# Maxima passes of four heads, a spread far score, and ranks by kind of task

## The edit

Three things change. A `sq` task multiplies four heads, into four banks. The job `s0` is gone: `c0` gives two columns, near and far, and a new TensorE task `fb` spreads the far column over the partitions by a float32 product with the identity. A table `LATER` adds a number to the rank of some kinds of tasks (for the kinds in `BY_STAGE`, by layer or job), `LEAD` goes from 105 to 96.5, and the limits of the bank groups and some planned durations change.

```diff
-    PAIRS_OF_ROWS = [(0, 1), (2, 3)]
+    PAIRS_OF_ROWS = [(0, 1, 2, 3)]
...
-        0: [("s0", 0), ("c0", 0), ("h0", 0), ("h0", 1)],
+        0: [("c0", 0), ("h0", 0), ("h0", 1)],
...
-    BANKS = {"unit": 4, "acc": 3, "dense": 3}
+    BANKS = {"unit": 5, "acc": 5, "dense": 5}
...
-    LEAD = 105
+    LATER = {
+        "add_0": -78, "add_1": -50, "ap_2": 13, "ap_3": 19, "bc": 4, "bt": -3, "dp": -76, "el": -67, "es": 21,
...
+    }
+    BY_STAGE = ("job", "job_lo", "job_hi", "spread", "re", "mk", "ex", "hi_v", "lo", "tr", "pv", "add", "rc", "fo", "em", "st", "nm",
+                "rs", "ap", "xt", "xt_hi", "xt_lo", "x_hi", "x_lo", "dv", "sc")
+    LEAD = 96.5
...
+        kind = f"{key[0]}_{key[2]}" if key[0] in BY_STAGE else key[0]
         tasks[key] = (ENGINE[key[0]], us, list(after), list(opens), list(closes), lands,
-                      (LEAD * key[1] + len(tasks) - first[key[1]], len(tasks)))
+                      (LEAD * key[1] + len(tasks) - first[key[1]] + LATER.get(kind, 0), len(tasks)))
...
             elif kind == "c0":
                 task(("job_lo", *key), 0.14, [("job", *key)], closes=[entry])
+                task(("fb", g), 0.5, [("job_lo", *key)], opens=[("bank", ("fb", g)), ("spread", (g, 0, 0))])
+                task(("spread", g, 0, 0), 0.5, [("fb", g)], closes=[("bank", ("fb", g))])
...
-            task(("tr", *key), ..., closes=[("split", key)], lands=2.0)
+            task(("tr", *key), ..., closes=[("split", key)], lands=2.7)
...
-                    dve.wait_ge(*square_done.at(g, t, b, h - h % 2))
+                    dve.wait_ge(*square_done.at(g, t, b, 0))
...
                     if job == "c0":
...
-                                ins = nc.tensor.matmul(bank[:, b * heads:(b + 1) * heads], turned[:, xp, t, b * P:(b + 1) * P],
+                                ins = nc.tensor.matmul(bank[:, b * 2:(b + 1) * 2], turned[:, xp, t, b * P:(b + 1) * P],
...
+                elif kind == "fb":
+                    pe.wait_ge(*dense_lo.at(g, "c0", 0))
+                    bank = bank_of("fb", g)
+                    for b in range(NB):
+                        ins = nc.tensor.matmul(bank[:, b * P:(b + 1) * P], ends0[s][:, b, 1:2].broadcast_to([P, P]), ident32[:],
+                                               start=True, stop=True)
+                    ins.then_inc(far_spread.sem, 1)
...
-                    both = (first_head, first_head + 1)
+                    both = PAIRS_OF_ROWS[0]
                     banks = [bank_of("sq", g, t, b, h) for h in both]
```

More of the change, by code:

```diff
@@ L83, in graph_layers_kernel @@
     ENGINE = {"load": "sp", "stack": "sp", "md": "sp", "tr": "sp", "store": "sp",
-              "xt": "pe", "job": "pe", "bc": "pe", "nr": "pe", "sc": "pe", "pv": "pe",
+              "xt": "pe", "job": "pe", "bc": "pe", "fb": "pe", "nr": "pe", "sc": "pe", "pv": "pe",
               "sq": "pe", "mt": "pe", "u": "pe", "pw": "pe", "bt": "pe",
@@ L95, in graph_layers_kernel @@
     BANK_KIND = {"sc": "unit", "sq": "unit", "u": "unit", "acc": "acc", "acc1": "acc"}
-    BANKS = {"unit": 4, "acc": 3, "dense": 3}
+    BANKS = {"unit": 5, "acc": 5, "dense": 5}
     HOP = 0.15
-    LEAD = 105
+    LATER = {
[3 rows of a table added]
+        -12, "job_hi_v": -26, "job_lo_g": 80, "job_lo_h2": 55, "job_lo_h3": 58, "job_lo_k": -2, "job_q": -25,
[5 rows of a table added]
+    }
+    BY_STAGE = ("job", "job_lo", "job_hi", "spread", "re", "mk", "ex", "hi_v", "lo", "tr", "pv", "add", "rc", "fo", "em", "st", "nm",
+                "rs", "ap", "xt", "xt_hi", "xt_lo", "x_hi", "x_lo", "dv", "sc")
+    LEAD = 96.5
     tasks = {}
@@ L137, in job @@
                 held = [("ones", (g,))]
-            elif kind == "s0":
-                held = [("spread", (g, 0, 0))]
             elif kind == "s2":
@@ L143, in job @@
                 held = [("val", (g, PHASE[kind]))]
-            task(("job", *key), {"c0": 0.65}.get(kind, 1.3 if kind in ("q", "k", "g", "s0", "s2", "f1") else 1.41), ready, opens=[entry] + held, closes=in_xt)
+            task(("job", *key), {"c0": 0.65}.get(kind, 1.34 if kind in ("q", "k", "g", "s2", "f1") else 1.42), ready, opens=[entry] + held, closes=in_xt)
             if kind == "f1":
@@ L154, in job @@
                 task(("job_hi", *key), 0.7, [("job", *key)], closes=[entry])
-            elif kind == "s0":
-                task(("spread", g, 0, 0), 0.5, [("job", *key)], closes=[entry])
             elif kind == "c0":
                 task(("job_lo", *key), 0.14, [("job", *key)], closes=[entry])
+                task(("fb", g), 0.5, [("job_lo", *key)], opens=[("bank", ("fb", g)), ("spread", (g, 0, 0))])
+                task(("spread", g, 0, 0), 0.5, [("fb", g)], closes=[("bank", ("fb", g))])
             elif kind == "f2":
@@ L167, in job @@
                 for h in range(HEADS[2]):
-                    task(("bc", g, h), 0.25, [("job_lo", *key)], opens=[("bank", ("bc", g, h)), ("spread", (g, 2, h))])
+                    task(("bc", g, h), 0.27, [("job_lo", *key)], opens=[("bank", ("bc", g, h)), ("spread", (g, 2, h))])
                     task(("spread", g, 2, h), 0.5, [("bc", g, h)],
@@ L185, in unit @@
             task(("ex", *key), 0.72, [("mk", *key)], opens=[("prob", key)], closes=[("masked", key)])
-            task(("hi_v", *key), 0.5, [("ex", *key)], opens=[("split", key)])
-            task(("lo", *key), 1.18, [("hi_v", *key)], closes=[("prob", key)])
+            task(("hi_v", *key), 0.56, [("ex", *key)], opens=[("split", key)])
+            task(("lo", *key), 1.22, [("hi_v", *key)], closes=[("prob", key)])
             task(("tr", *key), 1.25, [("lo", *key)] + [("job", g, VALUES[layer], n) for n in range(2)],
-                 opens=[("trans", key), ("bank", ("acc", g, layer, b // 2))], closes=[("split", key)], lands=2.0)
-            task(("pv", *key), {0: 1.4, 2: 0.37, 3: 1.4}[layer], [("tr", *key)] + value,
+                 opens=[("trans", key), ("bank", ("acc", g, layer, b // 2))], closes=[("split", key)], lands=2.7)
+            task(("pv", *key), {0: 1.42, 2: 0.38, 3: 1.42}[layer], [("tr", *key)] + value,
                  closes=[("trans", key), ("val", (g, layer))])
@@ L196, in highest @@
                 for both in PAIRS_OF_ROWS:
-                    task(("sq", g, t, b, both[0]), 0.33, [("q_hi", g, t), ("job_hi", g, "k", t)],
+                    task(("sq", g, t, b, both[0]), 0.36, [("q_hi", g, t), ("job_hi", g, "k", t)],
                          opens=[("bank", ("sq", g, t, b, h)) for h in both], closes=[("qk", (g,))])
@@ L214, in two_heads @@
                     task(("u", *key), 0.44, [("stack", g), ("md", g, t)], opens=[bank], closes=[("stack", (g,))])
-                    task(("ue", *key), 0.5, [("u", *key)], opens=[("prob", ("pt", *key))], closes=[bank])
-                task(("pw", g, j, kb), 1.01, [("ue", g, j, kb, e) for e in range(2)] + [("job_hi", g, "v", n) for n in range(2)],
+                    task(("ue", *key), 0.49, [("u", *key)], opens=[("prob", ("pt", *key))], closes=[bank])
+                task(("pw", g, j, kb), 1.03, [("ue", g, j, kb, e) for e in range(2)] + [("job_hi", g, "v", n) for n in range(2)],
                      opens=[acc], closes=[("prob", ("pt", g, j, kb, e)) for e in range(2)] + [("ones", (g,))])
@@ L229, in norm @@
             for p in range(HALF):
-                task(("ap", g, which, p), 1.02, [("rs", g, which)], opens=[("z", (g, "b3"))] if which == 3 else [],
+                task(("ap", g, which, p), 0.99, [("rs", g, which)], opens=[("z", (g, "b3"))] if which == 3 else [],
                      closes=[("z", (g, {0: "a0", 2: "a2", 3: "a3", "out": "b1"}[which]))] if which in (0, 2, 3, "out") else [])
@@ L410, in graph_layers_kernel @@
         W = {k: sb(f"w_{k}", [P, 2, CT, C], f16) for k in ("h0", "q", "k", "v", "f1", "f2", "h2", "g", "h3")}
-        W["s0"] = sb("w_s0", [P, 2, CT, P], f16)
         W["s2"] = sb("w_s2", [P, 2, CT, 64], f16)
-        W["c0"] = sb("w_c0", [P, 2, CT, HEADS[0]], f16)
+        W["c0"] = sb("w_c0", [P, 2, CT, 2], f16)
         sel_near = sb("sel_near", [64, HEADS[2]], f16)
@@ L428, in graph_layers_kernel @@
         far_r = [sb(f"far{i}", [64, N], f16) for i in range(POOLS["far"])]
+        ends0 = [sb(f"ends0{s}", [P, NB, 2]) for s in S2]
         near = [sb(f"near{s}", [P, NB, HEADS[2]]) for s in S2]
@@ L480, in graph_layers_kernel @@
         broadcast_done = Signal("broadcast_done", "bc")
+        far_spread = Signal("far_spread", "fb")
         near_turned = Signal("near_turned", "nr")
@@ L609, in bank_free @@
                 return spread_done.at(key[0], 2, key[1])
-            if kind == "job" and key[1] == "s0":
+            if kind == "fb":
                 return spread_done.at(key[0], 0, 0)
@@ L666, in graph_layers_kernel @@
         stage_g = xcur[3][:, 0:CT, :]
-        stage_near = xcur[3][:, CT, 0:CT].rearrange("p (t n) -> p t n", t=CT)
-        stage_s0 = xcur[3][:, CT + 1, :].rearrange("p (t n) -> p t n", t=CT)
```

(24 more changed lines are left out.)

## The program it belongs to

```python
# layer 0: one head, the score is a sum of two projections
h = x @ W;  s1 = h @ a1;  s2 = h @ a2
e = leaky_relu(s1[:, :, None] + s2[:, None, :], 0.2)
x = layernorm(x + elu(softmax(where(adj > 0, e, -big)) @ h))
# layer 1: eight heads of 32, q.k scores, then a two-product relu block with two norms
t = softmax(where(adj > 0, q @ k.T / sqrt(32), -big)) @ v
x1 = layernorm(x + t) * g1 + b1
f = relu(x1 @ w1 + bias1) @ w2 + bias2
x = layernorm(x + layernorm(x1 + f) * g2 + b2)
# layer 2: four heads of 64, scores as sums, as in layer 0; elu, residual, norm
# layer 3: one head, scores (x @ W1) @ (x @ W2).T, leaky relu; relu, residual, norm
```

## Baseline

| | before |
|---|---|
| profiled execution, us | 3401.22 |
| span of its profile, us | 3399.4 |
| TensorE busy, us | 3116.5 (92%) |
| VectorE busy, us | 2877.7 (85%) |
| ScalarE busy, us | 2750.4 (81%) |
| GpSimd busy, us | 2089.5 (61%) |
| maximum of one head's 128x512 scores on VectorE (L1187), ns | 684, and 82 to read the result |
| VectorE's wait for the products of those maxima, us | 124.5 in all |
| TensorE's longest kind of wait, for the transposing DMA (L1445), us | 70.2 in all |

### Profiler output for the unedited kernel

The page is one execution under the profiler, slowest core; times in us unless marked ns, Lnnn a source line. Parts: engine busy times, 40 slices in busy tenths (PEclk is TensorE's granted clock), DMA queues, the critical chain, the costliest instruction groups (busy, mean ns, idle before and its releaser), DMA issues. The chain is left out here.

```text
span 3399.4 us, 71343 instructions
## 1 busy us (share of the span) xinstructions
PE 3116.5 (92%) x23984; PEld 1685.6 (50%) x23984; DVE 2877.7 (85%) x7679; ACT 2750.4 (81%) x5847; POOL 2089.5 (61%) x2199
## 2 busy tenths in 40 slices
PE   5989999999999999999999999999999999999955
PEld 4444455555455555455555455555545555545433
DVE  5778888988898988888988888998888988888764
ACT  5677787888888888888888888888888888888874
POOL 4255667555667656567655566765566756656663
PEclk8998999999999999999999999999999999999987
DMA  4234344444345444345444444544444544445443
GB/s 111 46 63 75 76 91 91 92 89 91 80 92 97 91 88 92 78 88 103 86 91 94 88 79 97 91 94 88 88 79 94 99 87 94 86 75 88 88 81 75
DMA packets 877887, 295.09 MB, mean 87 GB/s; under 512 B 819792, under 2 KB 856400, under 8 KB 877520
## 3 DMA queue, kind: packets, MB, share of 16 engines
q1 hardware_dynamic: 875696, 289.54, 43.7%
q10 hardware_dynamic: 1824, 0.99, 0.1%
HBM read 21.43 MB, written 16.78 MB: 11 GB/s over the span
## 5 line engine op out<-in xcount | busy, mean ns | idle before, releaser
L797 POOL TENSOR_TENSOR split_r<-prob_r,split_r 128x512 f16<-128x512 f32 x768 | 915.9, 1202 | 981.0 <-DVE split_r L1222 980.8
L1187 DVE CUSTOM_DVE_ANT_0 unused<-bank_ps,neg_mask 128x512 bf16<-128x512 f32 x1024 | 663.3, 684 | 128.0 <-PE bank_ps L1380 124.5
L1445 PE MATMUL bank_ps<-val_r,trans_r 128*128 128x256 f16 (+1 forms) x9216 | 642.2, 221 | 71.4 <-DMA trans_r<-split_r 70.2
L1008 ACT ACTIVATE prob_r<-bank_ps 128x512 f32<-128x512 f32 x1024 | 579.4, 594 | 134.6 <-PE bank_ps L1397 130.4
L1445 PEld LDWEIGHTS bank_ps<-val_r,trans_r 128*128 128x128 f16 x9216 | 532.6, 99 | 305.3 <-DMA trans_r<-split_r 96.5
L986 ACT ACTIVATE prob_r<-masked_r,low_r 128x512 f32<-128x512 f32 x768 | 556.4, 726 | 94.1 <-DVE low_r L1172 89.7
L1222 DVE CAST split_r<-prob_r 128x512 f16<-128x512 f32 x768 | 546.1, 720 | 60.9 <-ACT prob_r L986 36.6
L1405 PE MATMUL bank_ps<-prob_r,value_ones 128*33 128x512 f32 (+1 forms) x2048 | 578.3, 610 | 4.3 <-ACT prob_r L1008 4.1
L1172 DVE CUSTOM_DVE_ANT_0 masked_r<-bank_ps,neg_mask 128x512 f32<-128x512 f32 x768 | 508.5, 679 | 22.2 <-ACT bank_ps L967 15.8
L974 ACT ACTIVATE bank_ps<-spread_r,near 128x512 f32<-128x512 f32 x640 | 428.7, 690 | 19.7 <-DVE low L1187 12.8
L1396 PE MATMUL bank_ps<-stack 98*128 98x512 f16 x1024 | 395.4, 386 | 20.0 <-DVE low L1187 7.5
(11 more groups left out here) (145 smaller groups left out, 5188.2 us busy)
## 6 DMA issues: line engine op xcount, KB each, us to landing
stack<-qk SPq DMA_DIRECT2D x384, 128.0 KB, 2.4
xcur<-in_x_dram SPq DMA_DIRECT2D x32, 512.0 KB, 4.0
out_dram<-z SPq DMA_DIRECT2D x32, 512.0 KB, 2.9
trans_r<-split_r SPq DMA_TRANSPOSE x768, 3.2
stack<-low_rows SPq DMA_DIRECT2D x128, 4.0 KB
qk<-in_adj_dram SPq DMA_DIRECT2D x1, 1024.0 KB, 8.0
z<-in_L_gnn_W_dram SPq DMA_DIRECT2D x4, 256.0 KB, 9.9
xcur<-in_L_gnn_w_qkv_dram SPq DMA_DIRECT2D x3, 256.0 KB, 12.8
```

Source lines behind the costliest of these rows:

```text
L797: nc.gpsimd.tensor_tensor(split_r[:, j, 1, :], prob_r[:, i, :], split_r[:, j, 0, :], ALU.subtract).then_inc(lo_done.sem, 1)
L1008: nc.scalar.activation(prob_r[:, entry("prob", "pt", g, *key), :], bank_ps[entry("bank", "u", g, *key)][:], ACT.Exp).then_inc(exp_done.sem, 1)
L1187: nc.vector.tensor_tensor_reduce(out=unused[:, nth % 2, :], in0=bank_ps[entry("bank", "sq", g, t, b, h)][:], in1=neg_mask[:, b, :], scale= ...
L1445: ins = nc.tensor.matmul(bank[:, at:at + width], trans_r[:, i, pp, jb, :], val(g, layer)[:, vp, jb, cols], start=(n == 0), stop=(n == len( ...
```

## Measured

Run time went down by 4.6%.

The changed kernel takes 3243.37 us, the median of 4 runs (3240.22 to 3250.27); the ratio to the kernel before is 0.9541 (95% interval 0.9524 to 0.9557). That is 157 us less, and 1.6 us under the lower end of the forecast range.

A forecast was written before the change was run, and what follows sets the result against it. The prediction took TensorE to bound the middle of the kernel. Savings of 70 and 42 us less 16 us added gave 96 us off, 3304 us; with the unpriced order it put 3310 us, between 3245 and 3390.

The forecast's parts named there:

- the maxima: Products of the maxima on TensorE: 512 pair passes become 256 passes of four, taking 70 us off.
- the far scores' projection: Six products on TensorE, held for 1.30 us, leave the kernel: 42 us off over 32 graphs.
- the spread: Four added float32 products of 128 columns on TensorE, priced at 0.59 us per four: some 16 us over 32 graphs.
- The four products side by side in 0.33 us: Maxima passes on TensorE: four row groups run side by side, so a pass of four takes 0.33 us.
- work taken off TensorE should therefore come off the end nearly one for one: Whole kernel: 96 us less TensorE work shortens the end nearly as much, unless VectorE, some 6% below, becomes the limit.
- The term that was left at nothing: the order: Rank table and smaller lead reorder nearly everything; no row prices that, and the forecast went from 3304 to 3310 us.
- The way to a slower end that was named: Four score banks stay closed during VectorE's maxima; at 0.6 us per pass, 256 passes lose 154 us, ending at 3458 us.

## Afterwards

### Why the prediction was right in its direction and wrong in its step

**The cause.** The gain comes from the order of the tasks, set by the rank table and the smaller lead for this very work. The changed kernel without the table and with the old lead took 3405.9 us, within 0.2% of the 3401 us of the old one beside it; with them it takes 3243.4, 162.5 us less. TensorE's busy time is nearly the same in the two (3036 us with an estimate for missing records, and 3031); its idle time is 364 us in the one and 208 in the other. The new work alone, under the old ranks (no table, lead 105), brought nothing: 3404.4 us with the new bank limits and 3455.5 with the old ones. The table with the new lead, limits and planned durations, on the old work, made the kernel slower: 3540.7 us. Only the two together pay.

**What was forecast of the work.** The sum said 96 us less for TensorE: 70 for the maxima, 42 for the far scores' projection, 16 back for the spread. In busy time the three came to 84, 48 and 37, together 95, and TensorE's whole busy time fell by 86 us. That 95 is so near 96 is partly luck: the three errors offset each other, and busy time has the fill of the products in it. In time held, in which the forecast put its savings, two terms were off. 512 passes of two stood in 459 unbroken stretches before, at 0.32 us each an estimated 147 us against 84 after, so 63 came off for the maxima and not 70. And the spread was put at half its size: it holds TensorE for 0.99 us per graph, 32 us in all (the 0.59 us per graph that the forecast read would make 19 us, and it took 16), since each of its float32 products is two instructions where the float32 transposes it was priced by are one. By these the sum would be 73 us. The four products side by side in 0.33 us came as read. The Trainium skill, "TensorEngine Tiling (Array Packing)", section "Tiling Modes", says that row tiles of 32 work independently of each other; these traces agree, with 0.32 us for two heads and 0.33 for four.

**The step that failed: "work taken off TensorE should therefore come off the end nearly one for one".** It was read from a busy share of 95% in the middle. Under the old ranks and the new bank limits the work went from TensorE, its idle time grew from 283 us to an estimated 358, and the end did not move (3404.4 us against 3401). Every engine follows a fixed order and waits in it for the tasks of others; here TensorE, done sooner, waited longer. That it was the order of those other tasks that held it is what the runs with and without the table bear out: with the table and the smaller lead its waits for VectorE went from 168 us to 69 and those for ScalarE from 90 to 30, those for DMA only from 77 to 65. Which single tasks they were was not isolated. Under the new order TensorE's work counts for more, but still not in full: when the products of each pass ran twice, which adds 54 us to it, the kernel took 28.9 us longer, and when they ran three times, which adds 110 us, 72.0 us longer. The Trainium skill, "Perfetto Trace Analysis", section "Identifying the Most-Contended Engine", says to work first on the engine that is busiest, and warns that TensorE's matmul busy share is no good measure of how close a kernel is to what the engine could do. The reason that the Trainium skill gives is the pipelining of matmuls. This case adds another one: at 92% busy before the change, TensorE's shorter work was worth nothing until the order changed.

**The term that was left at nothing: the order.** The forecast said that no row prices the reordering, and then put it at 6 us of loss. The runs show its size: 162.5 us of gain on the new work, and, there together with the limits and durations, 139 us of loss on the old. With the products of each pass run three times in the new order, TensorE has at least as much to do as before the change, and the kernel is still 86 us faster. The end of the kernel shows it too: from the store of the 28th of the 32 graphs to that of the last took 267 to 268 us under the old ranks, in the old kernel as with the new work and bank limits of 5, and 222 to 223 us with the table, however often the products ran (221.9 to 223.2 us). That is 45 us. It is no proof by itself: the old work under the new table, lead, limits and durations had a shorter end as well, 240.9 us, in a slower kernel.

**How much the work is worth inside the new order.** Two passes of two heads held TensorE for 0.64 us. With the products of each pass of four run twice it is 0.54 us and the kernel takes 3272.3, with three times 0.76 us and 3315.4; by a straight line between the two, 0.64 us would give an estimated 3292 us. So of the 157 us some 49 hang on the four-head pass being short, and the rest on the order and on the change of the far scores, which no run took out alone. This split is an estimate, and only holds inside this order: the old work under the same table, lead, limits and durations gets another order, and a bad one.

**The way to a slower end that was named**, four score banks closed at once while VectorE takes the maxima, was priced at 154 us, which gave 3458 us. The new work under the old ranks and the old limits took 3455.5 us, but that this is so near is luck. Raising the three limits took back only 51 us; the rest is the saved work that did not reach the end under the old ranks, a kernel of 3404.4 us where the forecast's sum had 3304. The halving of VectorE's wait for the products of the maxima, from 124.5 to 64.5 us, is the order's doing as well: with passes of four under the old ranks and the new limits it was 126.9. It does not tell the time by itself: with the products three times it was 141.4 us, in a kernel 86 us faster than before.

**What stays open.** Table and lead were taken out together, so their shares are not known. The three bank limits, too, were only changed together, and the spread of the far score was not tested alone. Nor is it known what a table fitted to the old work would have reached.

### What to carry to other kernels

- Where several engines are 80 to 95% busy and follow an order fixed ahead of time, the busiest one's work need not be the price of a change. Test it: double a cheap piece of work in place, under the same order, and see how much of it reaches the end. Here it was 54%, and 65% when it ran three times.
- A change of work and its order belong together. Changed work under old ranks can show no gain, and ranks fitted to one set of tasks can cost 4% on a set that differs little. Judge work and order as a pair, and fit the order again after every change of work.
- A task that takes many buffers of one group at once may need a limit with room beside it: four banks at once under limits of 4, 3 and 3 cost 51 us against limits of 5, 5 and 5. Which of the three limits it was is not known.

### What the runs showed of the hardware

A float32 product of 128x128 by 128x128 ran as two matmul instructions and held TensorE for a quarter of 0.99 us, 0.25 us (0.22 where the four held it least, for 0.89 us); a float32 transpose of the same size is one instruction, 0.12 us (eight of them hold TensorE for 0.93 us, from 1503.01 to 1503.94 us in the timeline of the kernel after). Four products on row groups of 32 ran in 0.33 us, two in 0.32; a second round of all four added 0.21 us, a third 0.22.
